# Sparse attention loop: the second halves of the near tiles take their selected rows by gathers instead of one-hot matmuls

## The edit

In a near tile the blocks k = 4 to 7 are now gathered as the far ones are; only k = 0 to 3 go by one-hot matmuls. So 12 of the 16 blocks of a phase are gathered: of the positions 0 to 15, these are 0, 1, 4, 5 and 8 to 15. In all 96 blocks with 384 indirect DMAs instead of 64 with 256. The near list, with the offset of its batch added, is transposed into `IDX` too, as the far one was. Of the broadcast of the index list only the first half is left, and 80 of 136 one-hot chunks go. The ring of six buffers and the order of the blocks stay.

```diff
--- before.py
+++ after.py
@@ -74,10 +74,10 @@
     return q, far, (far_tile if far else near_tile)(q), 2 * (r // 4) + r % 2
 
 
-def position(d):
-
-    q, k = divmod(d, 8)
-    return q * PER + 4 * (k // 2) + k % 2
+def gathered_rows(i):
+
+    q, far, tile, k = place(i)
+    return far or k >= 4
 
 
 def chunks(tile, k):
@@ -90,7 +90,7 @@
     units = []
     for i in range(NB):
         q, far, tile, k = place(i)
-        if not far:
+        if not gathered_rows(i):
             units += [(i, c) for c in range(chunks(tile, k))]
     return units
 
@@ -111,7 +111,7 @@
         for half in range(2):
             units += [(base - 5 + 2 * half + h // 2, 2 * q, half, h) for h in range(NIH)]
         units += [(base + 4 + h // 2, 2 * q + 1, 0, h) for h in range(NIH)]
-        units += [(base + 7, 2 * q, None, None)]
+        units += [(base + 7, 2 * q, None, None), (base + (14 if q else 7), 2 * q + 1, None, None)]
     return sorted(units, key=lambda u: u[0])
 
 
@@ -127,6 +127,8 @@
     return sorted(steps, key=lambda u: u[0])
 
 
+GATHERED = [i for i in range(NB) if gathered_rows(i)]
+G_AT = {i: d for d, i in enumerate(GATHERED)}
 ONEHOTS = onehots()
 OH_AT = {i: [n for n, u in enumerate(ONEHOTS) if u[0] == i] for i in range(NB)}
 INDEX = index_units()
@@ -302,9 +304,8 @@
         inverse = sb("inverse", [P, 3])
         best = sb("best", [P, NSEL])
         bidx = sb("bidx", [P, NSEL], U32)
-        bidf = sb("bidf", [P, 2, NSEL])
+        bidf = sb("bidf", [P, 4, NSEL])
         bidh = sb("bidh", [P, 2, NSEL], F16)
-        near0 = sb("near0", [P, NSEL])
         IDX = sb("IDX", [P, PHASES, P // 4], U32)
 
         arena_at = -(-nc.sbuf_base // 32) * 32
@@ -441,7 +442,7 @@
         mus_done, qr_ready = sem("mus_done"), sem("qr_ready")
         q_placed = [sem(f"q_placed{i}") for i in range(2)]
 
-        ix_done, ix_out, sc_used, far_ready, near_ready, idx_ready = (sem(n) for n in ("ix_done", "ix_out", "sc_used", "far_ready", "near_ready", "idx_ready"))
+        ix_done, ix_out, sc_used, list_ready, near_ready, idx_ready = (sem(n) for n in ("ix_done", "ix_out", "sc_used", "list_ready", "near_ready", "idx_ready"))
         idx_stored, oh_ready = sem("idx_stored"), sem("oh_ready")
         idxb_loaded = [sem(f"idxb_loaded{half}") for half in range(2)]
         gathered = [sem(f"gathered{i}") for i in range(GR)]
@@ -567,7 +568,7 @@
             sp.wait_ge(idx_stored, 16 * (q + 1))
             if q == 0:
                 sp.wait_ge(cq_ready, 4)
-            for half in range(2):
+            for half in range(1):
                 if q:
                     sp.wait_ge(oh_ready, len([i for i, c in ONEHOTS if i < q * PER - PER // 2 * (1 - half)]))
                 k = slice(half * 4 * BANK, (half + 1) * 4 * BANK)
@@ -724,18 +725,20 @@
             pool.drain()
             pool.memset(spare[:, 10:11], 0.0).then_inc(padded, 1)
             pool.wait_ge(kv_stored, 16 * B)
-            for q in range(PHASES):
-                for k in range(8):
-                    d = 8 * q + k
-                    if d >= GR:
-                        pool.wait_ge(ob_done, position(d - GR) + 1)
-                    if k == 0:
-                        pool.wait_ge(idx_ready, 3 * (q + 1))
-                        pool.wait_ge(ix_out, IX_AT[2 * q, None, None] + 1)
-                    for g in range(GB):
-                        pool.indirect_dma_start(G[d % GR][:, g, :], None, kv_rows,
-                                                bass.IndirectOffsetOnAxis(ap=IDX[:, q, k * GB + g:k * GB + g + 1], axis=0))\
-                            .then_inc(gathered[d % GR], 16)
+            lists = set()
+            for d, i in enumerate(GATHERED):
+                q, far, tile, k = place(i)
+                s = 2 * q + (0 if far else 1)
+                if d >= GR:
+                    pool.wait_ge(ob_done, GATHERED[d - GR] + 1)
+                if s not in lists:
+                    lists.add(s)
+                    pool.wait_ge(idx_ready, 3 * (s + 1))
+                    pool.wait_ge(ix_out, IX_AT[s, None, None] + 1)
+                for g in range(GB):
+                    pool.indirect_dma_start(G[d % GR][:, g, :], None, kv_rows,
+                                            bass.IndirectOffsetOnAxis(ap=IDX[:, s % PHASES, k * GB + g:k * GB + g + 1], axis=0))\
+                        .then_inc(gathered[d % GR], 16)
 
         def pe_turn(pe, tile, n, ready, base):
 
@@ -1018,7 +1021,8 @@
                 else:
                     pe.wait_ge(cq_ready, n - 1)
                 pe.matmul(bank[6 + n % 2][0:DCQ, :], WDQ[:, :], XT[:, n * BANK:(n + 1) * BANK], start=True, stop=True).then_inc(cq_done, 1)
-            pe_index(pe, INDEX[IX_AT[0, None, None]])
+            for s in range(2):
+                pe_index(pe, INDEX[IX_AT[s, None, None]])
 
             pe.wait_ge(cq_ready, 4)
             pe.wait_ge(kl_ready, 1)
@@ -1089,8 +1093,8 @@
                 pe.wait_ge(ix_out, v - 1)
             o = bank[v % 2]
             if half is None:
-                pe.wait_ge(far_ready, s // 2 + 1)
-                pe.transpose(o[0:NSEL, 0:P], bidf[:, s // 2 % 2, :], ident).then_inc(ix_done, 1)
+                pe.wait_ge(list_ready, s + 1)
+                pe.transpose(o[0:NSEL, 0:P], bidf[:, s % 4, :], ident).then_inc(ix_done, 1)
                 return
             tile = tile_of(s)
             b = tile // TB
@@ -1105,8 +1109,8 @@
             if x >= 2:
                 pe.wait_ge(gts_ready, x - 1)
             o = bank[4 + x % 2]
-            if far:
-                d = 8 * q + k
+            if gathered_rows(x):
+                d = G_AT[x]
                 pe.wait_ge(gathered[d % GR], 16 * GB * (d // GR + 1))
                 for g in range(GB):
                     m = pe.transpose(o[:, g * P:(g + 1) * P], G[d % GR][:, g, :], ident)
@@ -1144,7 +1148,7 @@
                 pe.wait_ge(pts_ready, x)
             for part in range(2):
                 m = pe.transpose(bank[6][:, part * P:(part + 1) * P], PB[x % 3][:, part * P:(part + 1) * P], ident)
-            if not far:
+            if not gathered_rows(x):
                 for g in range(GB):
                     m = pe.transpose(bank[6][:, 2 * P + g * DC:2 * P + (g + 1) * DC],
                                      GTS[x % 3][2 * DR:ROWKV, g * P:(g + 1) * P], ident[2 * DR:ROWKV, 2 * DR:ROWKV])
@@ -1161,7 +1165,7 @@
             pts = PTS[x % 2]
             pe.matmul(o, KVS[:, tile, 2 * DR:ROWKV] if k >= 4 else KV64[:, tile, :], pts[:, 0:P], start=True, stop=True)
             for g in range(GB):
-                rows = G[(8 * q + k) % GR][:, g, 2 * DR:ROWKV] if far else pts[:, 2 * P + g * DC:2 * P + (g + 1) * DC]
+                rows = G[G_AT[x] % GR][:, g, 2 * DR:ROWKV] if gathered_rows(x) else pts[:, 2 * P + g * DC:2 * P + (g + 1) * DC]
                 m = pe.matmul(o[:, g * STRIP:(g + 1) * STRIP], rows, pts[:, P + g * STRIP:P + (g + 1) * STRIP],
                               start=False, stop=True, skip_group_check=True)
             m.then_inc(ob_done, 1)
@@ -1308,7 +1312,8 @@
             for n in range(4):
                 act.wait_ge(cq_done, n + 1)
                 act.activation(CQ[:, n // 2, (n % 2) * BANK:(n % 2 + 1) * BANK], bank[6 + n % 2][0:DCQ, :], ACT.Copy).then_inc(cq_ready, 1)
-            act_index(act, INDEX[IX_AT[0, None, None]])
+            for s in range(2):
+                act_index(act, INDEX[IX_AT[s, None, None]])
             for n in range(2 * B):
                 if n >= 2:
                     act.wait_ge(q_placed[n % 2], 16 * 16 * (n // 2))
@@ -1350,10 +1355,9 @@
             act.wait_ge(ix_done, v + 1)
             o = bank[v % 2]
             if half is None:
-                q = s // 2
                 src = o[0:NSEL, 0:P].rearrange("p (g t) -> p t g", t=4)
                 for t in range(4):
-                    m = act.activation(IDX[t * NSEL:(t + 1) * NSEL, q, :], src[:, t, :], ACT.Copy)
+                    m = act.activation(IDX[t * NSEL:(t + 1) * NSEL, s % PHASES, :], src[:, t, :], ACT.Copy)
                     m.then_inc(ix_out if t == 3 else idx_ready, 1)
                 return
             n = min(scores_of(s), (half + 1) * BANK) - half * BANK
@@ -1377,11 +1381,10 @@
 
         def act_turned(act, x):
 
-            far = place(x)[1]
             act.wait_ge(tp_done, x + 1)
             if x >= 2:
                 act.wait_ge(ob_done, x - 1)
-            n = 2 * P if far else 3 * P
+            n = 2 * P if gathered_rows(x) else 3 * P
             act.activation(PTS[x % 2][:, 0:n], bank[6][:, 0:n], ACT.Copy).then_inc(pts_ready, 1)
 
         def act_weights(act, x):
@@ -1762,25 +1765,25 @@
                                              ALU.mult, ALU.add).then_inc(sc_used, 2 if h == 1 else 1)
                 return
             if step == "out":
-                f = bidf[:, q % 2, :]
+                f = bidf[:, s % 4, :]
+                if q >= 2:
+                    dve.wait_ge(ix_done, IX_AT[s - 4, None, None] + 1)
```

(24 more changed lines are left out.)

## The computation

```python
q_i = (x @ idx_wq).reshape(B, L, 4, 64); k_i = x @ idx_wk          # B, L = 2, 1024; x has 128 columns
I = einsum('bths,h->bts', relu(einsum('bthd,bsd->bths', q_i, k_i)), idx_w)
I = where(local, inf, I)            # local: kpos in [qpos-63, qpos]
I = where(kpos > qpos, -inf, I)
_, idx = top_k(I, 96)
c_kv = x @ W_dkv                                                    # 32 columns
key_c, value = (c_kv @ W_uk)[bi, idx], (c_kv @ W_uv)[bi, idx]       # 8 heads of 64
key_r = pope((x @ W_kr)[bi, idx], angles_k)                         # 32 columns
scores = (q_c . key_c + q_r . key_r) * scale
out = (softmax(scores) @ value) @ W_out
...
x = x + 0.5 * ffn(layernorm(x))     # attention over 16 heads, then 2 of 8 experts
x = x + sparse_attention(layernorm(x))
x = x + 0.5 * ffn(layernorm(x))
```

## The kernel as it stood

| | |
|---|---|
| time, median of 3 runs | 1746.84 us (1746.4 to 1747.43) |
| the profiled execution, its own time | 1745.13 us |
| its span in the profile | 1743.0 us |
| TensorE (PE) busy in the span | 1425.6 us, 82% |
| VectorE (DVE) busy | 1242.2 us, 71% |
| ScalarE (ACT) busy | 994.6 us, 57% |
| GpSimd (POOL) busy | 448.1 us, 26% |
| indirect DMAs on GpSimd | 256, 251.6 us busy, from 615.1 to 1150.0 us |

### One profiled run, no edit

The page is one execution under the profiler, slowest core; times in us unless marked ns, Lnnn a source line. Parts: engine busy times, 40 slices in busy tenths (PEclk is TensorE's granted clock), DMA queues, the critical chain, the costliest instruction groups (busy, mean ns, idle before and its releaser), DMA issues.

```text
span 1743.0 us, 31801 instructions
## 1 busy us (share of the span) xinstructions
PE 1425.6 (82%) x10514; PEld 925.5 (53%) x10580; DVE 1242.2 (71%) x2571; ACT 994.6 (57%) x1800; POOL 448.1 (26%) x751
## 2 busy tenths in 40 slices
PE   3699998599994645599898999995499999599994
PEld 2355554477773311265566556665245554467773
DVE  3578884687777556778878887754477886567777
ACT  2266666388882624355556545562166666388883
POOL 4122222000002060054556445532222222100000
PEclk8599999699997755699999989997599999689998
DMA  5211110022202124411222112212311110021100
GB/s 146 86 46 45 45 46 3 25 74 72 72 25 76 30 73 95 91 57 38 62 74 75 39 60 62 66 40 78 107 35 45 44 47 14 1 99 73 65 32 25
DMA packets 63685, 99.68 MB, mean 57 GB/s; under 512 B 20011, under 2 KB 43507, under 8 KB 61494
## 3 DMA queue, kind: packets, MB, share of 16 engines
q1 hardware_dynamic: 53910, 80.42, 14.6%
q0 software_dynamic: 8192, 16.79, 3.6%
q10 hardware_dynamic: 1456, 0.84, 0.2%
HBM read 73.42 MB, written 10.69 MB: 48 GB/s over the span
## 4 chain that ended last, share of the span: by engine, by line
PE 60%; DVE 12%; ACT 8%; issue 6%; DMA 5%; DVEq 4%; SPq 2%; ACTq 1%; POOL 1%; POOLq 0%
PE twin L964 10%; PE twin L954 6%; PE twin L811 6%; PE twin L789 5%; PE twin L1118 5%; PE twin L758 4%; DMA ffn<-arena 3%; ACT arena L1185 3%; DVEq L1750 3%; PE twin L1146 2%; PE twin L1134 2%; ACT experts L1260 2%; PE twin L763 2%; PE twin L1162 2%; PE twin L1099 2%
## 5 line engine op out<-in xcount | busy, mean ns | idle before, releaser
L1185 ACT ACTIVATE arena<-twin 128x1024 f32<-128x1024 f32 x288 | 293.7, 1023 | 176.5 <-PE twin L789 176.3
L736 POOL DMA_INDIRECT arena<-kv_rows,IDX x256 | 251.6, 983 | 335.1 <-PE twin L1165 215.4
L1441 DVE TENSOR_REDUCE arena<-twin 128x8 f32<-128x1024 f32 (+1 forms) x160 | 195.4, 1225 | 80.9 <-PE twin L758 41.3
L1490 DVE TENSOR_TENSOR experts<-arena,experts 128x512 fp32r<-128x512 f32 x256 | 171.6, 690 | 71.0 <-ACT experts L1260 71.0
L1258 ACT ACTIVATE arena<-twin,bias 128x512 f32<-128x512 f32 x256 | 185.6, 725 | 46.1 <-PE twin L954 46.0
L954 PE MATMUL twin<-experts,experts 128*128 128x512 f32 x768 | 196.5, 403 | 7.6 <-ACT experts L1260 5.6
L758 PE MATMUL twin<-ffn,ffn 64*128 64x128 f32 (+3 forms) x1152 | 154.2, 350 | 48.0 <-DMA arena<-arena 27.1
L1431 DVE TENSOR_REDUCE arena<-twin 128x2 f32<-128x1024 f32 x128 | 153.2, 1223 | 52.9 <-PE twin L758 49.4
L1260 ACT ACTIVATE experts<-twin,bias 128x512 fp32r<-128x512 f32 x256 | 186.8, 730 | 0.0
L964 PE MATMUL twin<-experts,experts 128*128 128x512 f32 x768 | 182.2, 389 | 0.0
L699 POOL TENSOR_SCALAR_AFFINE_SELECT arena<-arena 128x256 f32<-128x256 f32 x256 | 99.6, 407 | 316.6 <-ACT arena L1185 316.6
(11 more groups left out here) (253 smaller groups left out, 2229.2 us busy)
## 6 DMA issues: line engine op xcount, KB each, us to landing
arena<-wt_rows SPq DMA_DIRECT2D x16, 1024.0 KB, 4.7
arena<-in_L_ffn_w SPq DMA_DIRECT2D x32, 256.0 KB, 5.1
ffn<-q_rows SPq DMA_DIRECT2D x64, 128.0 KB
ffn<-k_rows SPq DMA_DIRECT2D x64, 128.0 KB
XT<-idx_rows SPq DMA_DIRECT2D x16, 512.0 KB
q_rows<-ffn SPq DMA_DIRECT2D x8, 512.0 KB, 4.9
k_rows<-ffn SPq DMA_DIRECT2D x4, 1024.0 KB, 9.2
arena<-kv_rows,IDX POOLq DMA_INDIRECT x256
```

The source lines that it names most:

```text
L736: pool.indirect_dma_start(G[d % GR][:, g, :], None, kv_rows, bass.IndirectOffsetOnAxis(ap=IDX[:, q, k * GB + g:k * GB + g + 1], axis=0))\
L1185: act.activation(PT[(UNITS * buf + u) % PT_RING].rearrange("p s n -> p (s n)"), twin[2 * u % S_RING][:, :], ACT.Exp, scale=float(HD) ** -0 ...
L1441: dve.tensor_reduce(to, scores.rearrange("p (s t k) -> p s t k", s=2, t=to.shape[2]), AX_X, ALU.max).then_inc(max_done, 1)
L1490: dve.tensor_tensor(H1R[tb % 2][1][:, f, :], H1[tb % 2][:, f, :], H1R[tb % 2][0][:, f, :].bitcast(F32), ALU.subtract)\
```

## Forecast, written ahead of the run

GpSimd's gather issue was taken to bound the sparse loop: 90 blocks from 736 us need 455 us, to 1191, plus an 11 us tail, ending at 1202 instead of 1163; 1746.8 + 39 = 1786 us, range 1773 to 1801.

## Measured

The edit cost 1.7% of the run time.

| | before | changed |
|---|---|---|
| time, median of 8 runs | 1746.93 us | 1777.06 us (1773.62 to 1779.68) |
| ratio | | 1.0169, 95% interval 1.0157 to 1.0182 |
| span of the profiled execution | 1743.0 us | 1774.5 us |
| its own time | 1745.13 us | 1776.25 us |

The change costs 30 us. Two answers of the trace bound the loop: from TensorE's first transposes of gathered rows to its first product of the output projection. The first windows are those of the kernel before, the second ones those of the changed kernel; columns are the length, then busy time (instructions) of PE, PEld, DVE, ACT and POOL, the granted clock, the DMA share and GB/s.

A forecast was written before the change was run, and what follows sets the result against it.

The forecast's parts named there:

- the case that GpSimd kept ahead: Sparse loop: gathers issue faster or overlap, so TensorE's 51 us come out in full, 1696 us; chance of faster 0.05.
- the gathers would make GpSimd the limit: Sparse loop: twelve gathered blocks per phase need 60.6 us on GpSimd, more than the 55 us a phase takes now.
- How long the gathers take: Sparse loop on GpSimd: 90 blocks behind the first six, from 736 us, need 455 us, to 1191 us.
- That buffers come free in time: Ring of six: a slot is wanted again 30 us after its gather began; its block is done some 20 us after that.
- The 5.05: GpSimd in the sparse loop: about 5.05 us per gathered block, from starts 1.25 us apart and a mean of 0.98 us.
- The tail behind the last gather: End of the sparse loop: four turns of 2.7 us stand behind the last gather, 11 us, so it ends at 1202 us.
- Where the loop of the kernel before ends: Sparse loop before the change: runs from about 723 to 1163 us, eight phases of 55 us each.
- The relief of TensorE: Near blocks: 240 one-hot matmuls (56 us) and small transposes (14 us) go, large transposes (19 us) come; about 51 us less.
- That the longer engine hides the shorter one whole: Sparse loop: GpSimd's gathers and the tail alone set the new end, 39 us later; TensorE's 51 us are not subtracted.

## Afterwards

### Why the prediction was right, and where its steps missed

The forecast was 1786 us (1773 to 1801), slower, because the gathers would make GpSimd the limit; the changed kernel takes 1777.1 us against 1746.9. Direction and mechanism held. One term was misread by 14 us and partly made up for by two others, and the time given for the case that GpSimd kept ahead was too low.

**The main cause: the issue of gathers on GpSimd.** The change raises the gathered blocks from 64 to 96. In the loop GpSimd issues 360 gathers one after the other, 0.94 us of work and a gap of 0.30 us by turns, about 5.0 us for a block of four; a phase with twelve such blocks needs 60 us, where a phase before took 452.4 / 8 = 56.6 us. This is shown by taking work away: with two of the four gathers of each block behind the first six left out, buffers and waits kept, the kernel took 1728.8 us instead of 1777.1, 48 us less. With seven buffers instead of six it took 1774.2 us, at the same pace of 5.1 us for a block, waits included, so the round trip of the buffers is not it. In the trace the busy engine is the issuing one, not the transfers: GpSimd's gaps are 0.30 us while the DMA engines are 22% busy in the loop. TensorE instead waits 47.8 us for gathered rows. The Trainium skill, "Perfetto Trace Analysis", section "What 'DMA-bound' means", tells these two apart: where the sequencer track of the issuing engine is solid with DMA instructions, the profiled time is the making of descriptors and not the moving of data. The trace agrees, but for the gaps of 0.30 us after each 0.94 us of DMA instruction.

**How long the gathers take: right.** Forecast 90 x 5.05 = 455 us from the first gather in the loop; measured 738.98 to 1197.87, 459 us, of which 6 us are two waits for buffers in the first phase. That buffers come free in time held nearly. The 5.05 came out better than its working: a mean of 0.98 us and a gap of 0.30 give 5.12 for four, but that mean holds gathers from ahead of the loop; in the loop it is 344.1 / 360 = 0.96. The tail behind the last gather was forecast as 11 us, four turns of TensorE at 2.7 us, and took 1208.3 - 1197.9 = 10.4. Its parts were others: 1.8 us until TensorE takes up the last rows, which the forecast left out, then 8.6 us of turns.

**Where the loop of the kernel before ends: wrong by 14 us.** The forecast set its end at 1163 us, and a phase at 55 us. The trace has blocks beyond that, and the output projection begins only here:

```profile
1176.99 1.27 PE L1068 MATMUL twin<-MO,arena 128*128 128x128 f32 x9
```

With 1177 the same sum gives 1202 - 1177 = 25 us instead of 39. The loop end came out at 1208.3, since the loop began 2.8 us later and the gathers took 4 us more; 1208.3 - 1177.0 = 31.3. The forecast was 9 us too high: an end read too early, 14 us, less the 7 us just named, to within 2 us. So the 1786 lies as near as it does partly by luck.

**The relief of TensorE: over-estimated, and not free behind GpSimd.** The forecast gave 1696 us if GpSimd kept ahead, all of 51 us. With half of the gathers left out the kernel took 1728.8 us, only 18 us below the kernel before, because of something the forecast passed over: the near list is now turned on TensorE between the index-score products, and these wait for ScalarE to read it, 13 us in six phases, with a lower clock of TensorE behind some of them (0.94 on average in that loop). With the list turned two positions later as well it took 1705.2 us at a mean clock of 0.97, a relief of 41 us. The last 10 us to the forecast's 51 go with waits for ScalarE, 39.8 us in that run and 27.8 before; no run took them away. With all gathers issued, turning the list later gave nothing (1778.8 us), so this second cost is hidden in the changed kernel.

**That the longer engine hides the shorter one whole: wrong.** The gathers added alone, with TensorE's old work kept, took 1809.4 us, 32 us above the changed kernel; 1777 to 1787 was expected. In that run GpSimd waited 42 us for buffers in the loop instead of 11, which accounts for most of the 32 us; and TensorE, with the work of the kernel before, was busy 451.7 us instead of 417.5, at a clock of 0.89 instead of 0.95. Six buffers didn't carry GpSimd over the stretches of one-hot blocks. So the 30 us are best put as 62 us for the gathers less 32 us of relief.

What stays open: with ten of sixteen blocks gathered the kernel took 1760.5 us, 14 us more than before, though GpSimd had 75 us of slack. Its trace shows the list's gaps with the lower clock behind them, worth some 21 us, but this variant was not run with the list turned later.

### What to carry to other kernels

When work moves from one engine to another, multiply out the receiving engine's instructions at their real spacing, gaps included, per phase of the loop, and compare with the phase's length: 12 x 5.0 us against 56.6 us tells the direction here, though GpSimd was only 26% busy over the kernel. An idle share didn't mean room here, and a ring of six buffers didn't average two uneven limits either: added gathers and removed matmuls each kept part of their price. Find the end of a loop by the first instruction of what follows it, and look where a new small instruction lands in an engine's order: one transposition put between products that share its PSUM banks was worth 24 us once the larger limit was gone.

### What the hardware showed that was not expected

A gap on TensorE of only 1.6 us, in a loop that otherwise kept it nearly fully busy, was followed by some 10 us at the lower of its two levels, 1.2 instead of 2.4 GHz (granted clock 0.53 from 836 to 845 us): two 64x448 products took 1.86 us instead of 1.02, a product 0.64 instead of 0.41. The same gap of 1.7 us at the same place of the run with half of the gathers left out brought no such fall (granted clock 1.00 from 828 to 836 us, two products 1.02 us, 0.41 us the one behind). In the changed kernel, where TensorE waits for gathers, the mean granted clock of the loop went from 0.95 to 0.88.
